# A fused graph-network kernel: by-source scatters taken apart from their ranks, table stage inside the first scatter

### What is the reference?

```python
# LN = layer norm, seg(v, i) = sum the rows v by index i
h = relu(LN(x))
z = concat([h[src], edge_attr_32]) @ W1 + b1            # layer 0: one row per edge
x = x + gelu(LN(concat([h, seg(gelu(LN(z)*g1+be1) @ W2 + b2, dst)]) @ Wu + bu)*gu+beu) + h
h = relu(LN(x))                                         # layer 1: two rounds
for i in range(2):
    h = rrelu(seg((h[src] + rel_emb[edge_type]) @ wn[i], dst)/deg_in + h @ wl[i])
x = x + h
h = relu(LN(x))                                         # layer 2: beta from tanh(edge_attr_8 @ w)
x = x + (beta * seg(h[src], dst)) @ W_lin.T
h = relu(LN(x))                                         # layer 3: summed the other way round
for W, b in ((W1, b1), (W2, b2)):
    h = relu(seg((h @ W.T + b)[dst], src)/deg_out)
return x + h @ W3.T + b3
```

### Which lines change?

- The edge ids are loaded first (destination ids ahead of all), in parts of 112, 15 and 1 partitions. `edge_attr_8` is loaded from ScalarE's queue into two buffers instead of one from SyncE's, and its sums are taken between 14 stretches of the counting by destination. Centring of weights is moved there too.
- The table stage is run in pieces inside the ranks by destination, once in 14 turns, with single buffers.
- The ranks by source keep only the sums: no payload per turn. Once in 14 turns (112 columns) the row numbers of the chunk are computed at once. A by-source record is one word (`dst * 256 + place`), read directly from the column.
- The 1568 by-source scatters are split: 672 (`NOW`) follow the chunks, 416 (`BESIDE`) are issued one after every 4 gathers of the message pass, 480 (`LATER`) after the message pass, beside stage 1. The column numbers of the last 480 go through DRAM.
- Gathers read their index column directly; the small copies of indices and the loops on GpSimd are gone (written out).

```diff
-RS = 2
+RS = 1
+CHUNK = 112
+NOW = 6 * CHUNK
+BESIDE = 1 * T // 4
...
-            def hidden_gathers(j):
...
+            def place(rows, loads, c, done):
                 pool.indirect_dma_start(
...
+                    out=rec_s[:, :], out_offset=bass.IndirectOffsetOnAxis(ap=rows[:, c:c + 1], axis=0),
+                    in_=loads[:, c:c + 1], in_offset=None).then_inc(done, 16)
+
+            def message_pass():
+                pool.wait_ge(beside_ready, 1)
+                for g in range(2 * TT):
+
+                    wait(pool, edge_part, g - 1)
+                    admitted()
+                    for t in range(4 * g, 4 * g + 4):
+                        pool.indirect_dma_start(
+                            out=ring3[:, t % W, :], out_offset=None, in_=tab_p[:, :],
+                            in_offset=bass.IndirectOffsetOnAxis(ap=idx[:, t:t + 1], axis=0)).then_inc(gathered[t % W], 16)
+                    for c in range(g * BESIDE // (2 * TT), (g + 1) * BESIDE // (2 * TT)):
+                        place(beside_rows, beside_loads, c, scattered_beside)
...
+            for c in range(NOW):
+                if c % CHUNK == 0:
+                    pool.wait_ge(rows_known, c // CHUNK + 1)
+                    admitted()
+                place(los_i, dst_i, c, scattered_now)
 
             pool.wait_ge(columns_ready, NRB)
             pool.wait_ge(carried, 4 * CT)
-            for k in range(2):
-                pool.wait_ge(scattered[k], 16 * W * CT)
-            all_stored(pool, 1)
-            copy(0, 0)
-            loop(pool, TT // 2, hidden_gathers, peel_first=True)
+            pool.wait_ge(tab_stored, 16 * NT)
+            message_pass()
+            pool.wait_ge(later_back, 32)
+            for c in range(LATER):
+                place(later_rows, later_loads, c, scattered_later)
...
+            act.wait_ge(fill_ready, 1)
+            for q in range(NE8):
+                wait(act, tanh_dot, q - 1)
+                k, c0 = q % 2, q * CE8
+                for a, b in PARTS:
+                    act.dma_start(chunks8[k][a:b, 0:CE8 * W], A["edge_attr_8"][a * C:b * C, :].rearrange("(p c) k -> p (c k)", c=C)[:, c0 * W:(c0 + CE8) * W]).then_inc(ea8_in[k], 16)
...
+            PE_TABLE = {5: table_turn, 7: table_first, 9: table_second}
...
+            def rank_sums(g, i, blk):
+
                 g0 = 2 * CT * g
...
+                for h in range(2):
+                    wait(dve, carried, g0 + 2 * (i - 1) + h + 1)
+                    onehot(oh[h], h, i, blk).then_inc(rank_onehots, 1)
+                for h in range(2):
+                    dve.wait_ge(ranks_in_psum, g0 + 2 * i + h + 1)
+                    v.tensor_tensor(prod[h], oh[h], pair[0][:, 512 * h:512 * h + 512], ALU.mult).then_inc(ranks_read, 1)
...
+            def ranks_by_source(after_chunk):
+                for q in range(C // CHUNK):
+                    n = CHUNK // W
+                    with dve.Fori(q * n, (q + 1) * n) as i:
+                        rank_sums(1, i, blk_s)
                         for h in range(2):
...
+                            dve.wait_ge(ranks_read, 2 * CT + 2 * i + h + 1)
+                            v.tensor_reduce(los[:, bass.ds(i * W + 4 * h, 4)], summed(h), AX, ALU.add).then_inc(pos_summed, 1)
+                    a, b = q * CHUNK, (q + 1) * CHUNK
+                    dve.wait_ge(pos_summed, 2 * n * (q + 1))
+                    straight(v.tensor_copy(whole_i, los[:, a:b]))
+                    straight(v.tensor_scalar(low_i, whole_i, P - 1, None, ALU.bitwise_and))
+                    straight(v.tensor_scalar(high_i, whole_i, 7, None, ALU.arith_shift_right))
+                    v.scalar_tensor_tensor(out=los_i[:, a:b], in0=low_i, scalar=float(ROWS), in1=high_i, op0=ALU.mult, op1=ALU.add).then_inc(rows_known, 1)
+                    dve.wait_ge(rows_known, q + 1)
+                    after_chunk(q)
...
+            DVE_TABLE = {1: table_mean, 2: table_square, 3: table_root, 4: table_scale, 9: table_first, 11: table_second}
+
+            for q in range(NE8):
+                lo, hi = q * CT // NE8, (q + 1) * CT // NE8
+                if q == 0:
+                    count(0, 0, blk_d, oh)
+                with dve.Fori(max(lo, 1), hi) as i:
+                    count(0, i, blk_d, oh)
+                if q == 0:
+                    dve.wait_ge(edges_in, 16 * 6)
+                    places(src_i, blk_s, los)
+                    straight(v.scalar_tensor_tensor(out=dst_i, in0=dst_i, scalar=256.0, in1=los, op0=ALU.mult, op1=ALU.add))
+                    centre_weights()
+                tanh_sums(q)
```

More of the change, by code:

```diff
@@ L130, in early @@
             return acc_view(at[0] - n, n)
-        X0, H0, HT0 = ([early(BW) for _ in range(2)] for _ in range(3))
-        TMP0 = early(BW)
-        WIDE = [early(2 * BW) for _ in range(2)]
+        X0, H0, HT0, TMP0 = (early(BW) for _ in range(4))
+        WIDE = early(2 * BW)
         assert at[0] <= 2 * ACCW
@@ L158, in build @@
         row_i = [small[:, 8 * k:8 * k + 8].bitcast(I32) for k in (4, 5)]
-        chunk8 = cnt
+        chunks8 = [cnt, base]
+        whole_i, low_i, high_i = (b.bitcast(I32)[:, 0:CHUNK] for b in (cnt, base, base_i))
+        los_i = los.bitcast(I32)
         rel_raw = ws(EC * P)
@@ L173, in build @@
         tile_sums = ws(2 * T)
+        beside_rows, beside_loads = (ws(BESIDE, I32) for _ in range(2))
         assert at[0] <= WORK
-        idx_w = [small[:, SLOTS * k:SLOTS * k + SLOTS].bitcast(I32) for k in (0, 1)]
-        idx_r = [small[:, 8 * k:8 * k + 8].bitcast(I32) for k in (0, 1)]
         ssq = [small[:, 16 + 4 * k:20 + 4 * k] for k in range(2)]
@@ L194, in build @@
         turned = pairs
+        LATER = C - NOW - BESIDE
+        later_rows, later_loads = (pairs[:, k * LATER:(k + 1) * LATER].bitcast(I32) for k in range(2))
+        later_d = dram("later_d", [2, P, LATER], I32)
         tile_block = small[:, 64:64 + TC]
@@ L209, in build @@
         weights_in = sem("weights_in")
+        shapes_in = sem("shapes_in")
+        dst_in = sem("dst_in")
         edges_in = sem("edges_in")
-        ea8_in = sem("ea8_in")
+        ids_clear = sem("ids_clear")
+        ea8_in = [sem(f"ea8_in{k}") for k in range(2)]
         fill_ready = sem("fill_ready")
@@ L257, in build @@
         beta_exp = sem("beta_exp")
-        idx_copied = sem("idx_copied")
+        x_in = sem("x_in")
+        tab_stored = sem("tab_stored")
+        wide_ready = sem("wide_ready")
+        wide_read = sem("wide_read")
+        scattered_now = sem("scattered_now")
+        scattered_beside = sem("scattered_beside")
+        scattered_later = sem("scattered_later")
+        pos_summed = sem("pos_summed")
+        rows_known = sem("rows_known")
+        beside_ready = sem("beside_ready")
+        later_parked = sem("later_parked")
+        later_back = sem("later_back")
         gathered = [sem(f"gathered{k}") for k in range(SLOTS)]
@@ L367, in loaded @@
         def loaded(n, k, m):
-            parts = k * min(n, 2)
-            if n < 2 and k == 1 and isinstance(m, int) and m == HALF - 1:
+            parts = k * min(n - 1, 1)
+            if n == 1 and k == 1 and isinstance(m, int) and m == HALF - 1:
                 parts += 1
@@ L516, in stage, with x_rows, table_stored @@
                 body(HALF - 1)
+            def x_rows(j):
+                wait(sp, h_ready, j)
+                r0 = j * B * P
+                sp.dma_start(seven(X0)[:, 0:FULL, :], A["x"][r0:r0 + FULL * P, :].rearrange("(b p) f -> p b f", p=P)).then_inc(x_in, 16)
+                m = NR if j == NT - 1 else P
+                sp.dma_start(seven(X0)[0:m, FULL, :], A["x"][r0 + FULL * P:r0 + FULL * P + m, :]).then_inc(x_in, 16)
+            def table_stored(j):
+                sp.wait_ge(result_ready, 1 + j)
+                sp.dma_start(node_rows(tab_p, j), WIDE.rearrange("p (b f) -> p b f", b=B)).then_inc(tab_stored, 16)
+            feed(0, True)
+            sp.wait_ge(fills_done, 16 * 16)
+            per = CT // 2 // NT
+            for j in range(CT // 2):
+                if j:
+                    feed(j, j < LAST // W // 2)
+                if j % per == 0:
+                    if j:
+                        table_stored(j // per - 1)
+                    x_rows(j // per)
+            table_stored(NT - 1)
             for k in range(2):
@@ L521, in _ @@
             rd = rec_d.rearrange("(p r) w -> p (r w)", p=P)
[L522 to L540, removed]
+            n = T // NRB * RD
+            for q in range(NRB):
+                wait(sp, columns_ready, q)
+                sp.dma_start(regroup, rd[:, q * n:(q + 1) * n]).then_inc(regrouped, 16)
+            sp.wait_ge(columns_ready, NRB)
+            sp.dma_start(ety_rows[:, :], etyf).then_inc(types_parked, 16)
+            sp.wait_ge(rows_known, C // CHUNK)
+            for k, v in enumerate((los_i, dst_i)):
+                sp.dma_start(later_d[k], v[:, NOW + BESIDE:C]).then_inc(later_parked, 16)
             rdt = rec_d.rearrange("(p r) w -> p (r w)", p=P)
```

(176 more changed lines are left out.)

178 lines of the change are left out of this document (60 added, 118 removed).

### What does the profiler show before the change?

The page is one execution under the profiler, slowest core; times in us unless marked ns, Lnnn a source line. Parts: engine busy times, 40 slices in busy tenths (PEclk is TensorE's granted clock), DMA queues, the critical chain, the costliest instruction groups (busy, mean ns, idle before and its releaser), DMA issues. The chain is left out here.

```text
span 20040.3 us, 272227 instructions
## 1 busy us (share of the span) xinstructions
PE 10685.4 (53%) x54522; PEld 8127.4 (41%) x54522; DVE 11310.1 (56%) x42179; ACT 2536.6 (13%) x6425; POOL 12744.2 (64%) x13853
## 2 busy tenths in 40 slices
PE   0633332222799999178886444334444677754444
PEld 0100000000688888145555333333333666653333
DVE  1866665555788888777775444454444444444444
ACT  0000000000344444034443000000000000000000
POOL 0277776666566565067775777737775577767776
PEclk9855555555899999599998555555555555555555
DMA  2011110000233333112223222232223222232223
GB/s 90 9 27 27 27 25 23 23 23 23 73 88 88 88 88 79 33 47 50 50 50 59 52 52 52 51 82 52 52 52 58 59 52 52 52 54 52 52 52 68
DMA packets 911640, 1046.10 MB, mean 52 GB/s; under 512 B 450386, under 2 KB 719578, under 8 KB 908756
## 3 DMA queue, kind: packets, MB, share of 16 engines
q0 software_dynamic: 446464, 794.71, 17.5%
q1 hardware_dynamic: 465108, 250.66, 4.5%
HBM read 909.96 MB, written 134.51 MB: 52 GB/s over the span
## 5 line engine op out<-in xcount | busy, mean ns | idle before, releaser
L905 PE MATMUL pair<-work 128*128 128x128 f32 x16640 | 3887.8, 408 | 4515.8 <-DMA work<-h_rows,small 2000.2
L1373 DVE TENSOR_TENSOR acc<-acc,pair 128x128 f32 (+1 forms) x9984 | 3297.9, 330 | 4910.4 <-PE pair L905 3638.2
L658 POOL DMA_INDIRECT work<-h_rows,small x4992 | 4751.9, 952 | 1600.0 <-issue 1304.3
L905 PEld LDWEIGHTS pair<-work 128*128 128x128 f32 x16640 | 3367.6, 300 | 4891.0 <-issue 3801.0
L607 POOL DMA_INDIRECT rec_d<-work,small x1568 | 1504.8, 960 | 1338.1 <-issue 1317.3
L1362 DVE TENSOR_SCALAR work<-consts,loc 128x128 f32<-128x128 f32 x8320 | 1885.0, 308 | 822.0 <-DVE acc L1373 820.4
L621 POOL DMA_INDIRECT work<-tab_p,small x1664 | 1648.2, 991 | 940.7 <-issue 488.9
L607 POOL DMA_INDIRECT rec_s<-work,small x1568 | 1513.6, 965 | 743.5 <-issue 499.8
L658 POOL DMA_INDIRECT work<-l3b_rows,small x1664 | 1584.1, 952 | 499.9 <-issue 416.8
L658 POOL DMA_INDIRECT work<-l3a_rows,small x1664 | 1583.5, 952 | 500.7 <-issue 416.9
L840 PE MATMUL pair<-work,ones_b 128*128 128x512 bf16 x784 | 476.2, 607 | 1758.3 <-DVE work L1182 1735.6
(11 more groups left out here) (222 smaller groups left out, 15044.6 us busy)
## 6 DMA issues: line engine op xcount, KB each, us to landing
work<-h_rows,small POOLq DMA_INDIRECT x4992, 2.5
rec_d<-acc SPq DMA_DIRECT2D x8, 3762.0 KB, 31.5
acc<-rec_d SPq DMA_DIRECT2D x13, 2304.0 KB
work<-rec_d SPq DMA_DIRECT2D x208, 144.0 KB, 2.2
work<-tab_p,small POOLq DMA_INDIRECT x1664
work<-l3a_rows,small POOLq DMA_INDIRECT x1664, 2.5
work<-l3b_rows,small POOLq DMA_INDIRECT x1664, 2.5
rec_d<-work,small POOLq DMA_INDIRECT x1568
```

What stands on the lines that cost most here:

```text
L658: pool.indirect_dma_start(out=ring_128[:, c, :], out_offset=None, in_=TABLES[n][:, :], in_offset=bass.IndirectOffsetOnAxis(ap=idx_w[k][:, ...
L905: last = mm(pair[h][:, at + c * P:at + (c + 1) * P], ring_128[:, slot + c, :], cols(sel_p[s], c), start=True, stop=True)
L1373: return v.tensor_tensor(dst, dst, srcv, ALU.add)
```

### What were the times without the change?

| what | value |
|---|---|
| median of the runs | 20037.32 us |
| the profiled execution's own time | 20042.11 us |
| its span in the profile | 20040.3 us |
| VectorE (DVE) busy | 11310.1 us, 56% |
| TensorE (PE) busy | 10685.4 us, 53% |
| GpSimd (POOL) busy | 12744.2 us, 64% |
| ScalarE (ACT) busy | 2536.6 us, 13% |
| SBUF-to-DRAM and DRAM-to-SBUF traffic | 1046.10 MB, mean 52 GB/s |

### Faster or slower?

Change in run time: -8.7%.

The changed kernel takes 18303.03 us (median of 4 runs, 18299.54 to 18305.72); the kernel before, run beside it, 20036.47 us (4 runs). The ratio is 0.9132 with a 95% interval of 0.9116 to 0.9148: 1733 us less. The profiled execution has a span of 18303.1 us. The engines' busy time hardly moved, TensorE 10683.7 us and VectorE 11116.4 us, GpSimd 12585.5 us: what went is idle time.

A forecast was written before the change was run, and what follows sets the result against it. Up to the message pass GpSimd's issue of scatters was taken as the bound, in the message pass TensorE. 20037 - 400 + 30 - 1250 + 40 + 20 - 20 gave about 18460 us; likeliest 18430 for rounding, range 18260 to 18600.

The forecast's parts named there:

- By source: Ranks by source: turns of 4.4 us, about 1000 us in all beside 672 scatters of 860 us; 2257 becomes about 1000, 1250 less.
- Message pass: TensorE sets the pace; 416 scatters wanting 530 us nearly fill GpSimd's waits for it, so 40 us are added.
- The rival: Message pass: scatters make gathers late, each of 416 groups loses 4.1 us, some 1700 us; end near 20150; chance of slower 0.03.
- Stage 1: Stage after the message pass: GpSimd empty for about 600 us, 480 scatters want 615 us, so 20 us are added.
- Start, to the first scatter: Before the first sort: counting no longer waits for edge_attr_8's load, first scatter near 430 us, 400 us earlier.
- First sort: Sort by destination: stays bound by scatters, table blocks fit mostly into VectorE's idle time; 30 us added.
- Gather passes: Five gather passes: they lose small copies, at most some tens of us; 20 us counted as gain.

### Why was the prediction right in sign and in range, and which of its steps missed?

The main cause of the gain is that scatters left the one stage in which nothing but their issue set the time. Of 1568 by-source scatters, 416 were put between the gathers of the message pass, whose pace TensorE sets, and 480 beside stage 1, where GpSimd had stood idle. With all 1568 put back among the ranks, and everything else of the change kept, the kernel took 19362.23 us instead of 18303.03: this split is 1059 us of the 1733 us gained. It was measured with the lighter turns of the ranks in place. A turn before took 10.1 us, some 4 us of it waiting for scatters; the 6 us of work left make about 1200 us in 196 turns, as an estimate, more than the 932 us that the whole stage takes now. So the split needed the lighter turns to pay in full; with the old turns it was not run.

- By source (ranking the edges by source and sending those scatters that follow at once). The prediction took this stage from 2257 us to about 1000 us: VectorE's 196 turns at 4.4 us, with planning and row numbers, and 672 scatters of 860 us beside them, a chunk later. Measured 2265 to 932 us. That a scatter's price on GpSimd bounds the stage held; the path that was to end last did not. A turn took 3.87 us, and VectorE was done after 805 us instead of 1000; the scatters, 65 us to the first and 867 us for all, set the end.
- Message pass. The prediction held that TensorE sets the pace and that 416 scatters fit into GpSimd's waits for 40 us. The pass took 22 us more than before; against a run with those scatters moved behind the pass it took 30.5 us more, while GpSimd's waits for TensorE between its gathers were 247.5 us instead of 831.3. The rival, gathers coming late and 4.1 us lost a group, would have shown as 1700 us and did not occur.
- Stage 1. The prediction added 20 us for 480 scatters that want little more than the time in which GpSimd stood idle. This term was too small: from the message pass's end to the next pass's first gather it took 711.5 us instead of 624.3. The scatters began 50.8 us after the pass's last one, when their column numbers had come back from DRAM, and they took 661 us, 1.38 us each, instead of the 1.28 us reckoned. So they ran on for 76 us after SyncE had issued the load that stands behind the stage's last stores, and that load itself came 12 us later than before. Some 22 us come back in the next pass, which no longer waits at its beginning.
- Start, to the first scatter. The prediction gave 400 us, because counting no longer waits for the load of edge_attr_8. Measured 440 us, but the step left out a second cause: the loads themselves became quick. With the sums over edge_attr_8 put ahead of the counting again, and the quick loads kept, the first scatter came only 85 us later. With the loads uncut as well, one transfer of 127 partitions instead of parts of 112 and 15, it came another 304 us later. Both causes act on the same wait, and counting beside uncut loads was not run, so how much the named cause would have given alone stays open; that the number came near is partly luck. The remaining 51 us were not run by themselves. The kernel before waited 159 us for the fills of the record buffers in DRAM, which the ids' scratch space no longer imposes, and the loads now have a queue and two buffers of their own.
- First sort. The prediction added 30 us for the table stage inside it; measured +13.2 us. VectorE had the idle time there: in its turns it waited 512 us for scatters before and 173 us after.
- Gather passes. The prediction counted 20 us for the dropped copies; measured 86 us for the five passes and the stages between them. The second of the five passes fell from 2111.3 to 2096.3 us, and the three behind it by 16.5, 15.7 and 15.7 us: 63 us in all. Most of the rest are the 22 us that the first of them no longer waits. This is read from the two traces; no run had the copies alone.

The misses (start -40, by source -83, message pass -18, first sort -17, passes -66, stage 1 +67) add up to -157 us; 30 us taken off the sum for rounding left the forecast of 18430 us 127 us too slow, inside its range of 18260 to 18600. That stage 1 missed the other way brought the total nearer, which is luck.

### What carries over to other kernels?

Work that one engine can only issue one by one is cheap where another engine sets the pace, and full price where it is itself the bound: look in the windows for stages with idle time on that engine, and ask whether the result is needed at once. Here a scatter cost 1.29 us of the end where GpSimd's issue set the time and 0.07 us between gathers under a busy TensorE. Before crediting an overlap, ask how fast the hidden load is by itself: making the load quick may reach the same gain. Here counting beside the load was worth 85 us once the load was quick.

### What did the runs show of the hardware?

Transfers of 127 partitions ran at 25 GB/s. The views of DMA traffic in a stretch of 80 us before (420 to 500 us) and of 200 us after (130 to 330 us), GB/s in 40 slices each:

```profile
GB/s 25 31 25 25 25 25 25 7 0 11 25 27 25 27 25 25 25 25 13 0 9 22 25 27 25 25 25 25 25 20 0 2 23 27 27 75 25 27 25 33
```

```profile
GB/s 92 0 0 0 0 93 0 0 0 0 92 0 0 0 0 91 0 0 0 0 91 0 0 0 9 82 0 0 0 65 26 0 0 0 93 0 0 0 0 65
```

Before, a chunk of 444.5 KB trickles at 25 GB/s for most of a turn of 22.5 us; after, the same chunk in parts of 112 and 15 partitions lands within one slice of 5 us. The Trainium skill (DMA: Bandwidth & Descriptors, Why a DMA increments its semaphore by 16 and not by 1) says that the number of DMA engines is the largest one up to 16 that divides the slowest dimension of both access patterns, so 127 partitions go to one engine and 112 to all 16. The traces agree, with 25 GB/s against 92 GB/s in a slice, and with 304 us of start between the run with the cut and the run without it, both with the sums ahead of the counting. They agree in the DMA engines' share too: while a chunk of 127 partitions was on its way (260 to 270 us before) the mean busy share of the 16 engines was 0.06, one in sixteen, and 0.31 in the slice in which a cut chunk landed (132 to 137 us after).

An indirect DMA cost GpSimd nearly the same whatever it moved: 0.96 us busy and 0.30 us of gap for scatters of one word a row, 0.97 us for those of 36 words and for gathers of 256. Between the gathers of the message pass a scatter took 1.00 us, and beside stage 1 more. The groups of the last 480 scatters in 6270 to 6850 us, during stage 1, and in 6856 to 6930 us, behind it:

```profile
L631 POOL DMA_INDIRECT rec_s<-pairs x419 | 444.6, 1061 | 186.4 <-issue 135.6 <-DMA pairs<-later_d 50.8
```

```profile
L631 POOL DMA_INDIRECT rec_s<-pairs x58 | 55.6, 959 | 20.4 <-issue 20.4
```

The mean falls from 1061 to 959 ns once the stage is over. Most scatters beside the stage are not slowed at all: of the 419, 341 took 0.96 us in the mean, and 78 took 1.31 to 1.87 us. What of the stage slows these was not tested.
